# Macaron block on one core: down weights and weight group 3 transposed by DMA in f16 halves

### What is the reference?

```python
def ffn(x):                              # fwht: normalised Walsh-Hadamard transform
    x = fwht(x * SU_ug) / 64
    up   = x @ W_up.T   * (Wscale_ug[:1024] * 64)     # W_up, W_gate: 1024 x 256
    gate = x @ W_gate.T * (Wscale_ug[1024:] * 64)
    h = silu(gate) * up
    h = fwht(h * SU_dp) / 64
    return h @ W_down.T * (Wscale_dp * 64)            # W_down: 256 x 1024

x = x + 0.5 * ffn(layernorm(x))
x = x + mix(layernorm(x))                # mix: @ (Wr + Wc) + bias, upper-triangular decay matrices
x = x + 0.5 * ffn(layernorm(x))
```

### Which lines change?

Weight group 3: ScalarE and VectorE make the scaled rows' high and low f16 halves ahead of the transposition (`w3_high`, `w3_low`), two DMA transposes put them into the fold's buffers, and the fold takes f16 operands from there. Down weights: the high and low halves are made from the rows in SBUF (`wdT_high`, `wdT_lo`), four DMA transposes follow, and the folds come later (chunks 10 to 12 in place of 9 to 11). The second half's scaling of the down weights moves from VectorE to ScalarE. In the pairs, the statistics of group 5 are taken before the last mixing sum in place of after it, with a wait for that group alone, and ScalarE normalises its first rows one place sooner.

```diff
-    F16_FOLDS = (2, 3)
+    F16_FOLDS = (2,)
...
-        TWD = [T[1], T[0], T[1], T[0]]
-        HWD = [Dn[0], Dn[1], Dn[0], T[1]]
+        HWD = [T[1], T[0], T[1], T[0]]
...
# SyncE
-            for j in range(1, NJC):
+            def transpose_wd(r):
+
+                if r == 0:
+                    sp.wait_ge(w_fold, 2 * NG)
+                sp.wait_ge(wdT_ready, r + 1)
+                sp.dma_start_transpose(bfl_u[:, r].rearrange("p h (t s) -> p (h t) s", t=TT),
+                                       wdh[:, r].rearrange("p h s -> p (h s)")).then_inc(wdT_in[r], 16)
+
+            sp.wait_ge(w3_lo, 4)
+            sp.wait_ge(w_fold, 4)
+            for kb in range(KB):
+                sp.dma_start_transpose(bfl_u[:, KB + kb].rearrange("p h (t s) -> p (h t) s", t=TT),
+                                       w3[:, kb].rearrange("p h a m d -> p (h a m d)")).then_inc(w3_in[kb], 16)
+            transpose_rows(1, 1)
+            for r in range(4):
+                transpose_wd(r)
+            for j in range(2, NJC):
...
# TensorE
-            def wd_transposes(r):
...
-                pe.wait_ge(wdT_ready, r + 1)
+                pe.wait_ge(wdT_in[r], 16)
...
                 if K == 2:
                     w_folds(2)
-                    w_transposes(3)
                 if K == 4:
                     w_folds(3)
                 if K == 7:
                     mx_broadcast()
-                    wd_transposes(0)
-                if K in (9, 10):
-                    wd_folds(K - 8)
+                if K == 10:
+                    wd_folds(0)
+                if K == 12:
+                    wd_folds(3)
...
-                if K == 9:
-                    wd_folds(0)
-                if 8 <= K < 11:
-                    wd_transposes(K - 7)
-                if K == 11:
-                    wd_folds(3)
+                if 11 <= K < 13:
+                    wd_folds(K - 10)
...
# ScalarE
+            def w3_high():
+                sc.wait_ge(rinv_ready, NG)
+                sc.wait_ge(w_T, 2)
+                for kind in (UP, GATE):
+                    sc.wait_ge(wb_ready, 4 * 2 + 2 * kind + 2)
+                    for i in range(2):
+                        at = NC * kind + 6 + i
+                        sc.activation(w3[:, :, HI, kind, i], wb[:, 0, kind, i, :].rearrange("p (b d) -> p b d", b=KB),
+                                      ACT.Copy, scale=rinv[:, at:at + 1]).then_inc(w3_hi, 1)
...
-            scale_rows(3)
+            w3_high()
+            wd_scale(1)
             w_hi(2)
-            wT_copy(3)
             silu(2)
             silu(3)
             wd_square(0)
+            silu(4)
             normalise(PREP, 1, 1)
             w_hi(3)
-            silu(4)
...
             act_his(7)
+            wdT_high(0)
+            wdT_high(1)
             silu(8)
-            wdT_copy(0)
-            wdT_copy(1)
+            wdT_high(2)
+            wdT_high(3)
...
# VectorE
             evict_up(0)
             w_lo(1)
             bfl_low(2)
-            dve.wait_ge(wd_in[1], 16)
-            dve.tensor_scalar(wds[:, 1, 1], wds[:, 0, 1], cols[:, C_WSD.start + 1:C_WSD.start + 2], None,
-                              ALU.mult).then_inc(wd_scaled[1], 1)
+            w3_low()
             evict_up(1)
...
             w_lo(2)
             evict_up(2)
-            bfl_low(3)
             evict_up(3)
+            evict_up(4)
             split_hi(1)
             w_lo(3)
-            evict_up(4)
...
-            wdT_lo(0)
-            wdT_lo(1)
+            for r in range(4):
+                wdT_lo(r)
             evict_up(8)
             act_los(8)
-            dve.wait_ge(feta_ready, 1)
-            wd_lo(0)
-            wdT_lo(2)
             evict_up(9)
             act_los(9)
-            wd_lo(1)
-            wdT_lo(3)
+            dve.wait_ge(feta_ready, 1)
             evict_up(10)
             act_los(10)
-            wd_lo(2)
+            wd_lo(0)
             evict_up(11)
-            wd_lo(3)
+            wd_lo(1)
             act_los(11)
             dve.wait_ge(x_in[2], 16)
             layer_stats(PREP, 2)
             mean_var(PREP, 2)
+            wd_lo(2)
             evict_up(12)
+            wd_lo(3)
             act_los(12)
...
# VectorE, the pairs
+                if v % 4 == 0 and i < NS:
+                    dve.wait_ge(x_mix, GROUPS[i][1] + 1)
+                    layer_stats(MIX, GROUPS[i][1])
+                    mean_var(MIX, B_LN[i])
                 if v:
                     lo_tile(v - 1, C21)
                 else:
                     mix_sum(NGRP - 1)
                     mix_end(NGRP - 1)
-                if v % 4 == 0 and i < NS:
-                    dve.wait_ge(x_mix, NGRP)
-                    layer_stats(MIX, GROUPS[i][1])
-                    mean_var(MIX, B_LN[i])
```

More of the change, by code:

```diff
@@ L230, in macaron_kernel, with wd_rows, wd_half, wd_folded @@
         c22 = {GATE: wn8[:, 6], UP: wn8[:, 7]}
-        a32_of = [a32[:, i] for i in range(NB)] + [wb6[:, u] for u in (2, 3, 4, 5, 0, 1)]\
+        wdh = wds[:, 1].rearrange("p b c k -> p (b c k)").bitcast(F16).rearrange("p (r h s) -> p r h s", r=4, h=2)
+        def wd_rows(r):
+            return wds[:, 0].rearrange("p b (c r) k -> p r (b c) k", r=4)[:, r]
+        def wd_half(r, h):
+            return wdh[:, r, h].rearrange("p (m k) -> p m k", k=P)
+        def wd_folded(r, c):
+            return HWD[r][:, :].rearrange("p (b c d) -> p c b d", b=2, c=2)[:, c]
+        def wdn_rows(ch, h):
+            return wdn[:, ch, h].rearrange("p (b d) -> p b d", b=2)
+        a32_of = [a32[:, i] for i in range(NB)] + [wb6[:, u] for u in (4, 5, 0, 1, 2, 3)]\
             + [xs0[:, i].rearrange("p h s -> p (h s)").bitcast(F32) for i in range(5)]
-        A32_FREE = {3: 2, 4: 2, 5: 3, 6: 3, 7: 4, 8: 4}
+        w3 = wb[:, 1].rearrange("p a m d -> p (a m d)").bitcast(F16)\
+            .rearrange("p (b h a m d) -> p b h a m d", b=KB, h=2, a=2, m=2)
         def as_units(tensor_2d):
@@ L321, in macaron_kernel @@
         bfl_lo = sem("bfl_lo")
+        w3_hi = sem("w3_hi")
+        w3_lo = sem("w3_lo")
+        w3_in = [sem(f"w3_in{kb}") for kb in range(KB)]
         w_fold = sem("w_fold")
@@ L334, in macaron_kernel @@
         wd_bfl = [sem(f"wd_bfl{b}") for b in range(2)]
-        wd_T = sem("wd_T")
+        wdT_in = [sem(f"wdT_in{r}") for r in range(4)]
         wsc_ready = sem("wsc_ready")
@@ L676, in w_folds @@
                     pe.wait_ge(had_ready, 1)
-                if q in F16_FOLDS:
+                if q in F16_FOLDS or q == 3:
                     pe.wait_ge(hadh_ready, 1)
+                    if q == 3:
+                        pe.wait_ge(wlo_ready, 4)
                     for kb in range(KB):
-                        pe.wait_ge(bfl_lo, KB * F16_FOLDS.index(q) + kb + 1)
+                        if q == 3:
+                            pe.wait_ge(w3_in[kb], 16)
+                        else:
+                            pe.wait_ge(bfl_lo, KB * F16_FOLDS.index(q) + kb + 1)
                         for h in (HI, LO):
@@ L736, in wd_folds @@
                     pe.wait_ge(wlo_ready, 2 * NG)
-                elif r == 2:
-                    pe.wait_ge(wdlo_ready, 2)
+                    pe.wait_ge(mxg_ready, 1)
+                else:
+                    pe.wait_ge(wdlo_ready, 2 * (r - 1))
                 for h in (HI, LO):
-                    mm = pe.matmul(HWD[r][:, :], hadh[:, :], wdT_u[:, r % 2, h], start=(h == HI), stop=(h == LO))
+                    mm = pe.matmul(HWD[r][:, :], hadh[:, :], bfl_u[:, r, h], start=(h == HI), stop=(h == LO))
                 mm.then_inc(wd_fold, 1)
@@ L805, in up_gate @@
                     for kb, w, h in HI_FIRST if first else BY_KB:
-                        if first and n == 4:
-                            pe.wait_ge(wlo_ready, K + 2)
+                        if first and n >= 4:
+                            pe.wait_ge(wlo_ready, K + n - 3)
                         mm = pe.matmul(banks[bank_of(K)][:, :], wug[:, kind, w, kb, c * P:(c + 1) * P],
@@ L924, in _ @@
                 if K == THREE_BANKS:
-                    pe.wait_ge(wdT_ready, 4)
                     pe.wait_ge(wdlo_ready, NC)
@@ L930, in _ @@
                 if LAG <= K < LAG + 4:
-                    pe.wait_ge(wdlo_ready, max(2 * (K - LAG) + 2, 6))
+                    pe.wait_ge(wdlo_ready, 2 * (K - LAG) + 2)
                     pe.wait_ge(wd_dn_ready, K - LAG + 1)
@@ L1006, in w_hi, with wd_scale @@
                                   scale=sk[:, kb:kb + 1]).then_inc(whi_ready, 1)
-            def wd_scale_first():
+            def wd_scale(b):
                 sc.wait_ge(cols_ready, 1)
-                sc.wait_ge(wd_in[0], 16)
-                sc.activation(wds[:, 1, 0], wds[:, 0, 0], ACT.Copy,
-                              scale=cols[:, C_WSD.start:C_WSD.start + 1]).then_inc(wd_scaled[0], 1)
+                sc.wait_ge(wd_in[b], 16)
+                sc.activation(wds[:, 1, b], wds[:, 0, b], ACT.Copy,
```

(62 more changed lines are left out.)

### Where does the old version spend its time?

How to read it: one execution, slowest core, us unless ns; L and a number is a source line. 1 busy time by engine, 2 the same in 40 slices (tenths; PEclk the granted TensorE clock), 3 DMA queues, 4 the chain that set the end, 5 groups by cost and what they waited for, 6 DMA issues and landing times.

```text
span 514.5 us, 8409 instructions
## 1 busy us (share of the span) xinstructions
PE 506.2 (98%) x3138; PEld 309.5 (60%) x3138; DVE 415.5 (81%) x733; ACT 274.8 (53%) x485; POOL 173.6 (34%) x189
## 2 busy tenths in 40 slices
PE   7999999999999999999999999999999999999997
PEld 6545565556655655655665565655556565656686
DVE  8987789898988889798997999997787767465661
ACT  4985676445444363444536356566866576454510
POOL 1998999513032130301514026033513351000000
PEclk9999999999999999999999999999999999999999
DMA  7911020201102020010201304210540154010012
GB/s 263 346 27 22 2 41 2 41 2 22 20 2 41 1 42 0 15 30 0 42 0 22 63 1 65 39 41 1 103 83 1 41 94 94 0 42 0 1 42 83
DMA packets 48210, 22.85 MB, mean 44 GB/s; under 512 B 41997, under 2 KB 44841, under 8 KB 48169
## 3 DMA queue, kind: packets, MB, share of 16 engines
q1 hardware_dynamic: 48168, 22.31, 17.7%
HBM read 7.88 MB, written 4.19 MB: 23 GB/s over the span
## 4 chain that ended last, share of the span: by engine, by line
PE 86%; DVE 7%; POOL 3%; issue 1%; ACT 1%; ACTq 0%; DVEq 0%; POOLq 0%
PE Dn L825 26%; PE G L808 12%; PE U L808 12%; PE T L808 10%; PE G L849 7%; PE U L849 7%; PE T L849 6%; PE G L825 1%; PE Dn L842 1%; PE T L825 1%; POOL wn L415 1%; DVE rmax L1280 1%; DVE xs L1486 1%; POOL wds L438 1%; DVE act L1438 1%
## 5 line engine op out<-in xcount | busy, mean ns | idle before, releaser
L825 PE MATMUL Dn<-wdn,act 128*128 128x256 f16 x1200 | 147.4, 273 | 1.4 <-DVE xs L1486 0.7
L825 PEld LDWEIGHTS Dn<-wdn,act 128*128 128x128 f16 x1200 | 117.2, 98 | 36.6 <-issue 1.4
L1105 ACT ACTIVATE act<-a 128x512 f16<-128x512 f32 x74 | 46.3, 629 | 74.5 <-DVE a L1433 54.4
L808 PE MATMUL G<-xT,wug 128*128 128x512 f16 x336 | 81.8, 379 | 0.3 <-DVE wug L1293 0.3
L808 PE MATMUL U<-xT,wug 128*128 128x512 f16 x336 | 81.7, 379 | 0.0
L530 POOL TENSOR_TENSOR nmean<-mv,mone 128x4 f32<-128x4 f32 x23 | 5.5, 237 | 190.0 <-DVE mv L1323 189.8
L1151 ACT ACTIVATE sil<-G,sug 128x512 f32<-128x512 f32 x58 | 39.5, 683 | 41.6 <-PE G L808 41.6
L808 PE MATMUL T<-xT,wug 128*128 128x512 f16 x264 | 60.6, 379 | 0.0
L808 PEld LDWEIGHTS U<-xT,wug 128*128 128x128 f16 x336 | 32.9, 98 | 38.9
L1438 DVE SCALAR_TENSOR_TENSOR act<-act,a 128x512 f16<-128x512 f16 x74 | 54.2, 741 | 0.0
L808 PEld LDWEIGHTS G<-xT,wug 128*128 128x128 f16 x336 | 32.7, 98 | 29.9 <-DVE wug L1293 0.8
(11 more groups left out here) (241 smaller groups left out, 857.0 us busy)
## 6 DMA issues: line engine op xcount, KB each, us to landing
xs<-in_L_attn_x_dram SPq DMA_DIRECT2D x7, 512.0 KB, 11.4
out_dram<-xs SPq DMA_DIRECT2D x14, 256.0 KB, 2.1
wn<-in_L_ffn_W_up_dram SPq DMA_DIRECT2D x4, 256.0 KB, 4.3
wn<-in_L_ffn_W_gate_dram SPq DMA_DIRECT2D x4, 256.0 KB, 4.5
wds<-in_L_ffn_W_down_dram SPq DMA_DIRECT2D x2, 512.0 KB, 6.8
xs<-in_L_attn_x_dram SPq DMA_DIRECT2D x2, 256.0 KB, 4.1
out_dram<-xs SPq DMA_DIRECT2D x4, 128.0 KB, 1.9
xT<-xhl SPq DMA_TRANSPOSE x19, 3.0
```

The lines of the kernel that those rows point to most:

```text
L808: mm = pe.matmul(banks[bank_of(K)][:, :], wug[:, kind, w, kb, c * P:(c + 1) * P], xT[:, fs, h, :, kb, :], start=(n == 0), stop=(n == 5))
L825: mm = pe.matmul(into[t // 2][:, (t % 2) * D:(t % 2 + 1) * D], acts[SLOT_OF[K]][:, a, t * P:(t + 1) * P], wdn[:, c, w, :], start=(c == 0 a ...
L1105: sc.activation(acts[SLOT_OF[K]][:, HI], a32_of[A32_SLOT[N]], ACT.Copy, scale=1.0 / LO_UP)\
```

### How fast was the old version?

| | before |
|---|---|
| median of 3 runs | 517.06 us (516.62 to 517.56) |
| the profiled execution's time | 516.4 us |
| its span | 514.5 us |
| TensorE busy | 506.2 us, 98% of the span |
| VectorE busy | 415.5 us, 81% |
| ScalarE busy | 274.8 us, 53% |
| GpSimd busy | 173.6 us, 34% |
| granted TensorE clock | full throughout |

### What did the forecast say?

TensorE was taken to bound the kernel, with one early wait behind GpSimd's chain; 517.06 us less 0.67 us, and a little for a lighter start, gave 516.2 us, range 514.6 to 517.6 us.

### What happened to the run time?

Run time went up by 0.7%.

| | before | changed |
|---|---|---|
| median of 6 runs | 516.56 us (516.27 to 517.56) | 520.25 us (519.09 to 521.36) |
| ratio to before, 95% interval | | 1.007 (1.0057 to 1.0082) |
| the profiled execution's time, span | 516.4 us, 514.5 us | 519.75 us, 518.0 us |
| GpSimd starts its own work after the down weights (`wdnorm`) | 42.51 us | 46.64 us |
| the down product of chunk 8 starts on TensorE (in chunk 19) | 88.93 us | 93.29 us |

What follows compares the result with a forecast made beforehand.

Steps and rivals of the forecast that it cites:

- The low halves push VectorE back by 0.75 us, and group 3's gain is just lost.: Before chunk 4: VectorE's eviction of chunk 2 ends some 0.75 us later, so the 0.87 us saved is lost.
- the strongest way to a slower kernel: Late DMA transposes of group 3 delay chunk 4, chunk 7 and GpSimd's start by about 1.5 us: 518.3 us; slower: 0.16.
- TensorE's savings are swallowed by GpSimd's chain.: Up to chunk 19: the 3.3 us taken off TensorE is not kept, as TensorE waits longer behind GpSimd's combination weights.
- 0.67 us gained from GpSimd's idle time.: GpSimd's chain: its 0.67 us wait for the statistics of group 2 goes, and the kernel gains that.
- The earlier statistics of group 5 are worth 0.: In the pairs: taking these statistics sooner sits beside no TensorE wait, so it gains 0.

### Why was the prediction wrong?

The changed kernel took 520.25 us where 516.2 us was forecast. **The main cause is one group of instructions: VectorE's low halves of weight group 3, with both tensor operands in SBUF, were held up by GpSimd's tensor_tensor instructions and took 5.35 us in place of 1.67 us.** With GpSimd's butterflies cut narrow and nothing else changed, the same instructions took 1.67 us, TensorE's 3.3 us wait in chunk 3 was gone and the kernel took 515.42 us. With group 3 alone added to the kernel before, it took 520.75 us; with group 3 alone taken back out of the changed one, 515.36 us.

- *The low halves push VectorE back by 0.75 us, and group 3's gain is just lost.* This is the step that failed. The direction was right, the size was not: the eviction of chunk 1 came 4.4 us later (31.09 against 26.65 us) and that of chunk 2 4.45 us (34.77 against 30.32 us). Of both, 0.46 us was there before the first of these instructions and is no effect of the change; the other 4.0 us are 5.35 us for the four instructions in place of 1.37 us for the scaling that stood there before. A delay of 0.75 us leaves them 2.1 us, or 0.53 us each, near the 0.42 us each that they take with GpSimd nearly idle: the term counted their work and nothing for GpSimd beside them. The trace of the kernel before had the answer in other rows. Its low split, both operands in SBUF, beside GpSimd's sums and differences (start us, busy us):

```profile
71.39 0.74 DVE L1433 SCALAR_TENSOR_TENSOR a<-T,beta,sil 128x512 f32<-128x512 f32 x1
72.05 3.51 DVE L1438 SCALAR_TENSOR_TENSOR act<-act,wb 128x512 f16<-128x512 f16 x2
```

  1.8 us each, against 0.68 us for the same split while GpSimd is idle (at 328 us), and 0.74 us for the neighbour that reads one operand from PSUM. The way before made the low halves of groups 2 and 3 by subtracting from PSUM, at 0.68 us each, those of group 2 beside the same butterflies. The change moved that operand of group 3 into SBUF, at a time when GpSimd has no gap. The Trainium skill, "SBUF — State Buffer", section "Who interferes with whom", says that a VectorE instruction with two SBUF inputs contends with a GpSimd instruction that reads SBUF and that the loser is blocked for the whole instruction; this trace agrees for the low halves: most of them lasted 1.49 us, about the 1.35 us of one GpSimd butterfly. It does not agree for GpSimd's multiplications of the scan coefficients, which read SBUF too: beside two of 2.85 us each, VectorE's splits with both operands in SBUF kept their 0.68 us in the kernel before. So GpSimd's tensor_tensor instructions, with two SBUF operands of their own, are what these runs show to hold VectorE up.

- *From there to the end.* TensorE idled 3.3 us, and then ran at the 1.2 GHz level (granted clock 0.51 from 31.2 to 34.6 us), so that the next six matmuls took 2.74 us in place of 1.46 us. TensorE therefore passed on the maximum over the down weights' scales, in chunk 7, at 44.42 in place of 40.30 us, GpSimd began its long chain at 46.64 in place of 42.51 us, and the down product of chunk 8 started at 93.29 in place of 88.93 us. That is +4.36 us, which the saturated TensorE behind it passes on. A run of the changed kernel with a mean clock of 1.000 still took 519.09 us, so the idle time is the larger part. The prediction did name this route, from chunk 4 over chunk 7 to GpSimd's start, as the strongest way to a slower kernel, but put it down to late DMA transposes of group 3: they took 2.71 us and landed at 33.9 us, and the fold that reads them ran at 37.1 us.

- *TensorE's savings are swallowed by GpSimd's chain.* Right as far as the waits show. With the down weights through DMA, the early statistics, and group 3 as before, the down product of chunk 8 started at 88.96 us against 88.93 us. TensorE was busy 504.7 in place of 506.2 us, and waited 1.6 us more in chunk 16 and 0.8 us more in chunk 19. With most of the arithmetic of GpSimd's scan coefficients left out as well, so that its later work began 5 us sooner, both waits were gone; but one of 2.5 us came at the first down product, behind VectorE splits that GpSimd's sums now held up, and the fastest runs took 514.87 us against 515.32 us. The savings did not come free there either.

- *0.67 us gained from GpSimd's idle time.* Wrong in the sum: the idle time went, but the two multiplications of the scan coefficients took 6.47 in place of 5.68 us, next to VectorE's and ScalarE's new splits of the down weights in SBUF (with the down weights as before and only group 3 changed, they took 5.68 us). The down product of chunk 8 did not start sooner.

- *The earlier statistics of group 5 are worth 0.* Wrong, and the row for it was in the list of waits of the kernel before: TensorE waited 1.05 us for a bank copy of ScalarE at 340 us. Right ahead of that copy ScalarE spent 1.08 us on the normalisation of group 5, after it had idled 4.9 us up to the SiLU ahead of both. The change puts the normalisation ahead of that SiLU, and the earlier statistics, no longer behind 2.5 us of the last mixing sum on VectorE, let it fit there. Both edits together on the kernel before gave 515.90 us (ratio 0.998, 0.997 to 0.9989) and the wait was gone; how much each of them gives was not measured. The 516.2 us forecast would have been 515.2 us with this 1.0 us. That this is near the 515.36 us measured without the new way of group 3 is partly luck: the forecast also counts 0.67 us that GpSimd did not give, from a start of 517.06 us where the kernel before has a median of 516.56 us over all six runs.

So the loss of 3.7 us is put together of three parts. Group 3 costs 4.0 us added alone (520.75 against 516.78 us) and 4.9 us by taking it back out (520.25 against 515.36 us). The earlier statistics and normalisation give back 1.0 us (515.90 against 516.90 us). The down weights' way through DMA gives nothing by the lowest runs (515.32 against 515.31 us) and 0.5 us by the medians (515.36 against 515.90 us), which stays open.

### What carries over to other kernels?

Before an operand of a VectorE instruction moves from PSUM to SBUF, look in the trace for a VectorE instruction that already has both inputs in SBUF beside a busy GpSimd, and take the duration from there: the profile counts the held-up time as busy, and no wait shows it. Work taken off TensorE is worth only what the next shared point lets through, so follow the chain to the first piece of another engine that doesn't move. Go through every row of the short list of TensorE's waits and ask of each what the change does to what ends it.

### What did the runs show of the hardware?

- A VectorE instruction with both tensor operands in SBUF, held up by GpSimd's tensor_tensor instructions, lasted up to about as long as one of them, in place of its own time: 128x256 halves 1.49 us beside butterflies of 1.35 us, 128x512 splits up to 2.51 us beside sums of about 2.3 us. Alone they take 0.48 and 0.68 us. GpSimd's butterflies lost little: six took 8.09 us, against 7.98 us in the kernel before.
- Not every GpSimd instruction that reads SBUF does this: beside the multiplications of the scan coefficients, tensor_scalar instructions of 2.85 us each, the 128x512 splits kept 0.68 us. The two multiplications took 6.47 us in place of 5.68 us once the new splits of the down weights ran beside them. No run separates VectorE's part in this from ScalarE's.
- It goes the other way too, and as far. With only the earlier statistics and normalisation added to the kernel before, two of GpSimd's instructions on 128x4 elements (a tensor_tensor and a tensor_scalar), which take 0.20 and 0.19 us in the kernel before, took 1.09 and 1.24 us beside VectorE's mixing sums of 1.20 and 1.23 us, whose operands all lie in SBUF.
- The same kernel can lose TensorE's full clock in some executions and not in others. With the coefficients' arithmetic left out, the profiled execution waited 2.5 us at one point and kept its full clock; four of ten runs of the same kernel had a mean clock of 0.997 and took 3 us longer than the other six. Where in them the clock fell was not profiled, and so it is not shown that this wait was the cause. The Trainium skill, "TensorE: Matmul & The Clock Gate", section "Wait — 56ns, not 53.3ns?", gives 426.7 ns and 215.7 ns from start to start of 512-column matmuls at the two levels; the trace agrees at full clock, with 1.29 us for six in the chain.
